# Edge windows set by ScalarE, small chains and DMA issues reordered, the end of one convolution moved behind the next

### What does this kernel compute?

```python
x = x + conv3x3(gn(x), W0) + b0          # A: zero padding
x = x + newton_schulz_inverse(gn(x), 5)  # B: X = X (2I - W X) on each 128x128 channel
x = x + circular_conv3x3(gn(x), W2)      # C: an FFT product, which is a circular convolution
x = x + conv3x3(gn(x), W3)               # D: zero padding, last row and column of the result are zero
```

### What does the change do?

It does eight things. (1) Each of A and D has its two edge windows set by an ACT activation in `high_parts` (first and last group), no longer by VectorE in `win_stats_2`. (2) In the middle cycles `win_mean` of A stands between the two squares of round 0, `win_stats_2` of A ahead of the first V step, `win_var` and the square root one power earlier. (3) In cycle 0 x1(1) is stored and loaded ahead of the stores of x2(0). (4) The row statistics' products of C(0) stand among the transposes of cycle 1. (5) In the last cycle the statistics and weights of D(6) come later in round 1, its last two groups run behind C(7), and the first data groups of C(7) are made ahead of them. (6) The first group of every convolution multiplies by the rounded weights first, with separate waits for the rounded data, the rest of the data and the rest of the weights. (7) With `split` the rest of the data of group 0 is made between the two parts of the weights. (8) x(0) and x(1) are issued by three queues (SyncE 0 and 1, ScalarE 2 and 5, GpSimd 3 and 4).

```diff
@@ win_stats_2
-            first = dve.tensor_scalar(c.win[:, 0, :], c.win[:, 0, :], edge_keep[:, 0:1], col(c, ADD), ...)
...
-                last_window(dve, c).then_inc(c.s_fix, 1)
+                if is_tail(c, b):
+                    dve.wait_ge(c.s_out, at(NG, b))
+                dve.tensor_copy(col(c, OUTB), col(c, MEAN)).then_inc(c.s_fix, 1)
@@ high_parts
+            if c is not cC and g in (0, NG - 1):
+                e, k = (0, 0) if g == 0 else (1, NBLK - 1)
+                act.activation(c.win[:, k, :], c.win[:, k, :], ACT.Identity, bias=col(c, ADD + e),
+                               scale=edge_keep[:, e:e + 1]).then_inc(c.s_edge, 1)
+                act.wait_ge(c.s_edge, at(2, b, e + 1))
@@ conv_weights
             link(dve.tensor_copy(c.w[:, 0, :], c.scaled[:, :]))
+            if split:
+                low_parts(dve, c, b, 0)
             dve.tensor_tensor(c.w[:, 1, :], ...).then_inc(c.s_w, 1)
@@ conv_group
+            if g == 0:
+                for dx in range(TAPS):
+                    tap(0, 0, dx)
+                pe.wait_ge(c.s_dl, at(NG, b, 1))
+                for dx in range(TAPS):
+                    tap(0, 1, dx)
+                pe.wait_ge(c.s_w, at(1, b, 1))
+                for dx in range(TAPS):
+                    ins = tap(1, 0, dx)
@@ sp_cycle
+            if not prev:
+                store_x1(sp, i + 1)
+                load_x1(sp, i + 1)
             store_x2(sp, i, 0)
             store_x2(sp, i, 1)
-            if nxt:
+            if nxt and prev:
...
-                store_y(sp, i - 1)
+                store_y(sp, i - 1, range(NG if nxt else NG - 2))
@@ pe_norms
+                if isinstance(b, int) and b == 1 and ch == 0:
+                    row_mean(pe, st_C, sC_bn, sC_sum, 0)
+                if isinstance(b, int) and b == 1 and ch == 1:
+                    row_var(pe, st_C, dev_C, sC_bn, sC_sum, 0)
@@ pe_square, pe_cycle
+                if mean and s == 1:
+                    win_mean(pe, *mean)
...
-            pe_square(pe, i, 0)
-            if prev and nxt:
-                win_mean(pe, cA, i + 1)
+            pe_square(pe, i, 0, (cA, i + 1) if prev and nxt else None)
             pe_power(pe, i, 0, 1)
-            pe_power(pe, i, 0, 2)
             if prev and nxt:
                 win_var(pe, cA, i + 1)
+            pe_power(pe, i, 0, 2)
@@ pe_end
-                conv_group(pe, cC, i, g, (cD, i - 1))
+                conv_group(pe, cC, i, g, (cD, i - 1, NG - 2))
+            for g in (NG - 2, NG - 1):
+                pe.wait_ge(cC.s_out, at(NG, i, g + 1))
+                conv_group(pe, cD, i - 1, g, None)
@@ act_cycle
+                if not nxt and g == 3:
+                    high_parts(act, cC, i, 0)
+                    high_parts(act, cC, i, 1)
@@ act_end
+            conv_out(act, cD, i - 1, NG - 2)
+            conv_out(act, cD, i - 1, NG - 1)
             win_sqrt(act, cD, i)
@@ dve_cycle
                 win_stats_1(dve, cA, i + 1, 2, 3)
+                win_stats_2(dve, cA, i + 1)
             dve_step(dve, i, 0, 0, 0)
-            if middle:
-                win_stats_2(dve, cA, i + 1)
             dve_step(dve, i, 0, 0, 1)
@@ block.sync, block.scalar
-            for g in SP_X:
+            for g in SP_X01:
                 load_x(sp, 0, g)
...
+            for g in ACT_X01:
+                load_x(act, 0, g)
+            for g in ACT_X01:
+                load_x(act, 1, g)
```

More of the change, by code:

```diff
@@ L152, in __init__ @@
                 self.s_sd = sem(f"sqrt_{name}_ready")
-                self.s_fix = sem(f"win_{name}_fixed")
+                self.s_fix = sem(f"win_{name}_mean_ready")
+                self.s_edge = sem(f"win_{name}_edge_set")
                 self.s_w = sem(f"w_{name}_ready")
@@ L170, in __init__ @@
                 self.s_stat, self.s_sum, self.s_ve, self.s_sd = own.s_stat, own.s_sum, own.s_ve, own.s_sd
+                self.s_edge = own.s_edge
                 self.s_fix, self.s_w, self.s_dh, self.s_dl = own.s_fix, own.s_w, own.s_dh, own.s_dl
@@ L242, in build @@
         s_y_pool = sem("y_stored_by_pool")
-        s_first, s_last = sem("first_window_fixed"), sem("last_window_fixed")
         s_tail = [sem(f"last_win_D{p}_loaded") for p in range(3)]
@@ L249, in build @@
         SP_X, POOL_X = (0, 1, 2, 5), (3, 4)
+        SP_X01, ACT_X01 = (0, 1), (2, 5)
         SP_Y, POOL_Y = (0, 2, 4, 5), (1, 3)
@@ L409, in col @@
             return c.col[0:rows, j:j + n]
-        NWIN_1, NWIN_2, NWIN_3 = 3, 8, 3
+        NWIN_1, NWIN_2, NWIN_3 = 3, 7, 3
         NWIN = NWIN_1 + NWIN_2 + NWIN_3 + 2
@@ L466, in win_stats_2 @@
             link(dve.tensor_scalar(col(c, NEG), col(c, MEAN), -1.0, None, ALU.mult))
[L467 to L472, removed]
             if c is not cD:
-                link(dve.tensor_tensor(col(c, OUTB, rows=OP), col(c, MEAN, rows=OP), bias[:, :], ALU.add))
-            else:
[L476 to L480, removed]
-                last_window(dve, c).then_inc(c.s_fix, 1)
+                dve.tensor_tensor(col(c, OUTB, rows=OP), col(c, MEAN, rows=OP), bias[:, :], ALU.add)\
+                    .then_inc(c.s_fix, 1)
+            else:
+                if is_tail(c, b):
+                    dve.wait_ge(c.s_out, at(NG, b))
+                dve.tensor_copy(col(c, OUTB), col(c, MEAN)).then_inc(c.s_fix, 1)
             assert link.n == NWIN_1 + NWIN_2
-        def last_window(dve, c):
-            return dve.tensor_scalar(c.win[:, NBLK - 1, :], c.win[:, NBLK - 1, :], edge_keep[:, 1:2],
-                                     col(c, ADD + 1), ALU.mult, ALU.add)
         def win_stats_3(dve, c, b):
@@ L495, in win_stats_3, with win_weights, conv_weights @@
             half_rsqrt(dve, link, col(c, INV), col(c, VE), col(c, SD), col(c, T1))
-        def win_weights(dve, c, b):
-            conv_weights(dve, Chain(dve, c.s_chain, NWIN, b, NWIN - 2), c, b, col(c, INV))
-        def conv_weights(dve, link, c, b, inv):
+        def win_weights(dve, c, b, split=False):
+            conv_weights(dve, Chain(dve, c.s_chain, NWIN, b, NWIN - 2), c, b, col(c, INV), split)
+        def conv_weights(dve, link, c, b, inv, split):
             if c is not cA1:
@@ L526, in high_parts @@
                     act.wait_ge(cA.s_acc, at(NG, b + 2, g + 1))
+            if is_tail(c, b) and g == 0:
+                act.wait_ge(s_tail[0], 16 * n_tail[0])
             if is_tail(c, b) and g == 2:
@@ L530, in high_parts @@
                 act.wait_ge(s_tail[2], 16 * n_tail[2])
-            if is_tail(c, b) and g == 5:
-                act.wait_ge(s_last, 1)
+            if is_tail(c, b):
+                act.wait_ge(c.s_acc, at(NG, b - 1, g + 1))
             if g == 0:
                 act.wait_ge(c.s_fix, at(1, b, 1))
-                if c is not cA1:
+                if c is not cA1 and not is_tail(c, b):
                     wait(act, c.s_acc, at(NG, b))
@@ L612, in conv_group @@
             if g == 0:
-                pe.wait_ge(c.s_w, at(1, b, 1))
-            pe.wait_ge(c.s_dl, at(NG, b, g + 1))
+                if c is cC:
+                    pe.wait_ge(s_chainC, at(perRC, b, perRC))
+                else:
+                    pe.wait_ge(c.s_chain, at(NWIN, b, NWIN))
+                pe.wait_ge(c.s_dh, at(NG, b, 1))
+            else:
+                pe.wait_ge(c.s_dl, at(NG, b, g + 1))
             if c is cC:
@@ L621, in conv_group, with tap @@
             elif prev is not None:
[L622 to L628, removed]
+                pe.wait_ge(prev[0].s_out, at(NG, prev[1], (prev[2] if len(prev) > 2 else NG) - 1 + g))
+            def tap(wp, dp, dx):
+                return pe.matmul(conv_ps[g % 2][0:OP, 0:kn, :], c.w[:, wp, dx * OP:(dx + 1) * OP],
+                                 c.d[:, dp, k0:k0 + kn, dx:dx + W],
+                                 start=(wp, dp, dx) == (0, 0, 0), stop=(wp, dp, dx) == (1, 0, TAPS - 1))
+            if g == 0:
[7 more added lines that the diff above has]
+                    ins = tap(1, 0, dx)
+            else:
+                for dx in range(TAPS):
+                    tap(0, 0, dx)
+                    tap(0, 1, dx)
+                    ins = tap(1, 0, dx)
             ins.then_inc(c.s_acc, 1)
@@ L753, in products, with pe_square @@
             ins.then_inc(done, 1)
-        def pe_square(pe, b, r):
+        def pe_square(pe, b, r, mean=None):
             for s in range(2):
                 ch = 2 * r + s
+                if mean and s == 1:
+                    win_mean(pe, *mean)
                 pe.wait_ge(s_R0, at(NCHK, b, ch + 1))
@@ L805, in pe_cycle @@
             pe_square(pe, i, 1)
+            pe_power(pe, i, 1, 1)
             if not nxt:
                 win_mean(pe, cD, i - 1)
-            pe_power(pe, i, 1, 1)
             pe_power(pe, i, 1, 2)
+            pe_power(pe, i, 1, 3)
             if not nxt:
                 win_var(pe, cD, i - 1)
-            pe_power(pe, i, 1, 3)
             pe_apply(pe, i, 1, 1)
@@ L817, in pe_cycle @@
             pe_apply(pe, i, 1, 3)
```

(64 more changed lines are left out.)

### Where does the old version spend its time?

One profiled execution on the slowest core, in us unless ns is written; L12 is line 12 of the kernel. 1 busy time (PEld: TensorE's weight loads), 2 busy tenths in 40 slices (PEclk: granted clock), 3 DMA queues, 4 the chain that ended last, 5 costly groups with the idle time before them and its releaser, 6 DMA issues.

```text
span 671.5 us, 12714 instructions
## 1 busy us (share of the span) xinstructions
PE 595.3 (89%) x3880; PEld 504.8 (75%) x3880; DVE 534.4 (80%) x1510; ACT 342.4 (51%) x681; POOL 188.1 (28%) x283
## 2 busy tenths in 40 slices
PE   0596976999998999989998999999999999897755
PEld 0375975788878887879878887889878887896544
DVE  2887566799888898899888998899889978497560
ACT  0254525564467447555457347555556447632432
POOL 6020440044214240244114241334014131430202
PEclk9998996999999999999999999999999999997878
DMA  5151043227233344326414534425424323402332
GB/s 155 58 153 47 30 145 104 62 42 213 93 98 90 99 147 144 104 49 192 140 51 91 148 126 122 112 63 179 133 60 106 103 96 103 96 33 67 106 94 62
DMA packets 85859, 69.07 MB, mean 103 GB/s; under 512 B 7886, under 2 KB 77166, under 8 KB 84910
## 3 DMA queue, kind: packets, MB, share of 16 engines
q1 hardware_dynamic: 82366, 63.98, 33.6%
q0 software_dynamic: 3456, 4.63, 2.7%
HBM read 31.84 MB, written 25.30 MB: 85 GB/s over the span
## 4 chain that ended last, share of the span: by engine, by line
PE 62%; DVE 14%; issue 10%; SPq 4%; DMA 4%; ACT 4%; POOL 1%; DVEq 0%; POOLq 0%; ACTq 0%
PE conv_ps L626 36%; PE V_ps L752 12%; PE R_ps L752 7%; PE R_ps L717 3%; SPq L274 3%; DVE V L1022 2%; DMA x<-x_dram 2%; DMA win_A<-x 1%; ACT U L869 1%; DVE col_A L474 1%; PE V_ps L734 1%; DVE st L565 1%; PE conv_ps L734 1%; DMA win_D<-out_C 1%; DVE VT L1028 1%
## 5 line engine op out<-in xcount | busy, mean ns | idle before, releaser
L626 PE MATMUL conv_ps<-d_C,w_C 128*96 128x512 f32 (+1 forms) x486 | 112.4, 389 | 7.6 <-POOL d_C L658 6.2
L626 PEld LDWEIGHTS conv_ps<-d_C,w_C 128*96 128x96 f32 x486 | 76.1, 166 | 39.1 <-issue 7.6
L626 PE MATMUL conv_ps<-d_A,w_D 128*96 128x512 f32 (+1 forms) x432 | 102.0, 387 | 3.5 <-DVE w_D L508 3.5
L626 PE MATMUL conv_ps<-d_A,w_A 128*96 128x512 f32 (+1 forms) x378 | 87.5, 386 | 3.7 <-DVE d_A L515 3.7
L1224 POOL TENSOR_TENSOR RC<-RY 128x512 f32<-128x512 f32 x32 | 40.5, 1287 | 174.7 <-ACT RY L863 174.7
L626 PEld LDWEIGHTS conv_ps<-d_A,w_D 128*96 128x96 f32 x432 | 66.0, 164 | 26.8 <-DVE w_D L508 3.6
L658 POOL TENSOR_TENSOR d_C<-d_C,ones_all 128x8 fp32r<-128x8 f32 (+1 forms) x96 | 23.2, 277 | 197.8 <-DVE d_C L515 197.8
L626 PEld LDWEIGHTS conv_ps<-d_A,w_A 128*96 128x96 f32 x378 | 58.6, 165 | 25.4 <-DVE w_A L508 3.7
L647 ACT ACTIVATE out_D<-conv_ps,col_D 96x508 f32<-96x508 f32 (+1 forms) x48 | 30.8, 642 | 70.7 <-PE conv_ps L626 70.3
L647 ACT ACTIVATE out_C<-conv_ps,col_C 96x512 f32<-96x512 f32 (+1 forms) x48 | 31.1, 648 | 61.1 <-PE conv_ps L626 61.1
L752 PE MATMUL R_ps<-RY 128*128 128x128 f32 x512 | 61.4, 278 | 0.4 <-ACT RY L863 0.4
(11 more groups left out here) (183 smaller groups left out, 1166.2 us busy)
## 6 DMA issues: line engine op xcount, KB each, us to landing
win_C<-rows_dram SPq DMA_DIRECT2D x40, 256.0 KB, 4.1
x<-x_dram SPq DMA_DIRECT2D x16, 512.0 KB, 4.3
rows_dram<-x SPq DMA_DIRECT2D x32, 256.0 KB
y<-out_D SPq DMA_DIRECT2D x160, 48.0 KB
win_D<-out_C SPq DMA_DIRECT2D x7, 1056.0 KB, 6.8
x_dram<-out_A SPq DMA_DIRECT2D x35, 192.0 KB, 2.8
win_A<-x SPq DMA_DIRECT2D x84, 64.0 KB
win_A<-x POOLq DMA_DIRECT2D x56, 64.0 KB, 2.8
```

What stands on the lines that cost most here:

```text
L626: ins = pe.matmul(conv_ps[g % 2][0:OP, 0:kn, :], c.w[:, wp, dx * OP:(dx + 1) * OP], c.d[:, dp, k0:k0 + kn, dx:dx + W], start=n == 0, stop= ...
```

### How long did it take before?

| what | value |
|---|---|
| time, median of 3 | 674.72 us (672.36 to 674.86) |
| profiled execution | 673.51 us, its span 671.5 us |
| TensorE busy | 595.3 us, 89% of the span |
| VectorE busy | 534.4 us, 80% |
| ScalarE, GpSimd busy | 342.4 us, 51%; 188.1 us, 28% |
| mean DMA rate | 103 GB/s |
| chain that ended last | PE 62%, DVE 14%, issue 10% |

### What did the forecast say?

TensorE was taken to bound the kernel, so only its idle time counts: 9 + 4 + 4 + 3 + 2 = 22 us, less 2 for waits surfacing elsewhere, gives 654.5 us, 8 times in 10 between 646 and 664 us.

### What happened to the run time?

Run time went down by 3.3%.

The kernel after takes 651.82 us (median of 4 runs, 649.04 to 653.21), the kernel before beside it 673.89 us (4 runs). The ratio is 0.9669, 95% interval 0.963 to 0.9708: 3.3% faster. TensorE's matmuls are busy for as long as before (595.3 us before); what went is idle time.

The account below looks back on a forecast made before the run.

Parts of the forecast that it names:

- waits that would surface elsewhere: Whole kernel: 2 us taken off the 22 us of gains for waits appearing in other places.
- the start: Wait for the first mean: eight loads instead of 14 save some 3 us, edges and weights' order 1 us: 4 us.
- the middle cycles: TensorE's wait for the V step: edges gone and chain moved save 1.5 us in each of six cycles: 9 us.
- cycle 0: x1(1), issued some 7 us earlier, no longer holds TensorE 3.7 us; with C(0)'s products moved: 4 us.
- the end: Last cycle: 3 us net from D(6)'s groups, C(7)'s earlier start and weights' order, plus 2 us from D(6)'s chain.
- the forecast's fourth microsecond: Start: 1 us from the edges and the weights' order, beside some 3 us from fewer loads.
- D(6)'s last two groups filling the gap ahead of D(7): End, 640 to 650 us: about 3 us of work fills TensorE's 5.9 us idle gap.
- D(6)'s chain leaving the V steps: Last cycle: moving this chain out of the V steps gains 2 us more.
- The order of the weights: End: the weights' order gives 1 us back against D(7)'s mean coming 1 us later.
- The way to no gain: Earlier mean product holds second square 2 us in six cycles, late stores hold the end: 678 us; slower, chance 0.04.
- D(6)'s late stores: End: D(7)'s first output must wait for them; in the no-gain case they hold the end.

### Why the total came out, and which of its terms did not

The forecast was 654.5 us, from 22 us of gains less 2 for waits that would surface elsewhere (taken from 674.72 us, these 20 us give 654.7); measured were 651.8 us, 22.1 us less than the 673.9 us of the kernel before, timed beside it. The two profiled executions are 20.4 us apart, as the one after is the slowest of its four. In them the start, up to the last store of x1(0), brought 0.6 us where 4 were forecast, the middle cycles 11.0 where 9 were, cycle 0 3.3 for 4 and the end 5.5 for 5. That a start put too high and a middle put too low nearly cancel is luck. A wait did surface elsewhere, but in a place that the forecast had not looked at, and it was worth more than the 2 us (below).

**The main cause: a small VectorE chain that stood beside GpSimd's additions.** The forecast took 9 us for TensorE's wait of up to 1.7 us in each middle cycle. A's statistics stood between VectorE's two V steps, where beside GpSimd's additions the two edge writes took 1.31 and 1.25 us and the output bias 1.24 (0.34, 0.35 and 0.15 us ahead of them), so the second V step came late and TensorE waited for it. That is the mechanism: between C(0) and C(6) 11.0 us went, 1.8 us in each of six cycles and over half of the 20.4 us, and the waits for V (10.6 us) are gone. The forecast named the edges and the place of the chain together; either alone is enough. Moving the chain ahead of the V steps, with the edges left on VectorE, takes the kernel before from 674.0 to 663.6 us; giving the edges to ScalarE and leaving the chain in its place gives 663.5; and the kernel after with the chain put back takes 650.9. The stretch from C(0) to C(6), 446.2 us before, takes 434.4 to 435.8 us in all three and 435.2 us in the kernel after, so its gain is this one wait.

**The start: the step that failed.** The forecast read 14 load issues on one queue as the bound and took 3 us for eight. VectorE began its statistics at 15.30 us before and at 15.33 after, and with two queues again the kernel takes 651.8 us. The chain of waits had shown the issues and a last transfer of 4.4 us; earlier issue only stretched that transfer to 7.85 us. The transfers bound it: the DMA engines moved 182 to 203 GB/s from 2 to 15 us in both kernels, and a part of that was x(1), issued early and not needed before 28 us. Holding x(1) until x(0) is in completes x(0) at 12.4 us. The Trainium skill bears on this in "DMA: Bandwidth & Descriptors", section "Issuing engines are not separate DMA queues": transfers issued by different engines run on the same 16 DMA engines, and issuing from several at once saves only the time of issuing. The rows agree: in the kernels traced x(0) is complete at 14.9 to 15.2 us with two queues and at 14.4 to 15.2 with three. What did come is the forecast's fourth microsecond, for the edges and the weights' order. TensorE's wait ahead of A(0) is 3.7 us before, 3.3 with the edges alone on ScalarE and 2.0 after. The last store of x1(0), at 40.9 us before and 40.3 in the profile after, is at 39.2 to 39.9 us in six other kernels with the same start, so the start brought 0.6 to 1.7 us.

**Cycle 0: right.** The forecast took 4 us for x1(1) and C(0)'s products; 3.3 us went there. With x1(1) stored late again the kernel takes 654.9 us, 3.1 us more, and TensorE waits 2.6 us for VectorE's VT again. C(0)'s moved products were not tried alone; little is left for them.

**The end: the sum right, its parts wrong.** The forecast took 3 us net, mainly for D(6)'s last two groups filling the gap ahead of D(7), and 2 us for D(6)'s chain leaving the V steps. 5.5 us went, but not there. With the two groups back ahead of C(7) the kernel takes 650.5 us, no more than the 651.8 with them moved: there they fill a wait for C(7)'s padding columns instead, which is 4.8 us with the groups moved and 1.5 us with them back. With D(6)'s statistics and weights in their old places as well it takes 651.7 us, and from C(6) to D(7) still 84.9 us, 5.2 us less than before. So nearly all of the gain is of what that kernel keeps: the edges on ScalarE (0.5 us of it alone), the rounded weights first, C(7)'s first data groups made earlier, and the first half of C(7)'s row statistics, which the full change also makes earlier and the short diff doesn't show. The last two were not tried alone, so which of them gave the larger share stays open. The order of the weights, priced at 1 us here, is real: with the weights complete before any product of any convolution the kernel takes 655.0 us, 3.2 us more, and TensorE's waits ahead of A(0) and D(7) grow from 2.0 us each to 3.3 and 3.2.

**What was not foreseen: the same contention, made anew.** The forecast named it for A's chain and didn't look where D(6)'s would land. Before, VectorE's second V step stood behind that chain; after, the chain itself stands beside GpSimd's six additions. Five operations of 0.16 to 0.23 us take 1.16 to 1.19 us each, and TensorE stands 3.4 us at the variance product; in the profile its granted clock is then 0.50 of full speed in 587 to 593 us. With GpSimd's sums cut to one column per matrix the kernel takes 646.5 us, 5.3 us less, clear of the noise. With the chain moved past GpSimd's work, and nothing left out, it takes 648.9 us; that is within the noise of 651.8, but in its trace the operations are quick and TensorE waits 0.2 us at that product.

**The way to no gain** that the forecast named, the earlier mean product holding the second square, did not come: in a middle cycle the mean product ran at 343.74 us, directly behind the first square's products, and the next followed at 343.88. Nor did D(6)'s late stores hold the end: D(7)'s first output waited 1.07 us for them, and D(7) took 13.4 us, 13.2 before.

### What carries over to other kernels?

Ask of every chain of small VectorE operations what GpSimd does at that moment, and put it before or behind that work: here its place was worth as much as taking its largest operations away. When a queue of issues ends in a transfer, look at the transfer rate before adding queues; if the rate is already level, hold back what isn't needed yet. The gains of two remedies for one wait aren't added, and work moved to fill one gap is taken from another that it may have filled as well.

### What did the runs show of the hardware?

- VectorE operations on one or two columns took 1.16 to 1.19 us while GpSimd ran tensor additions of 128 by 512 between SBUF tensors, and 0.16 to 0.23 us with those cut short; just one went through for each GpSimd instruction of 1.25 us. GpSimd's own pairs kept their 2.48 to 2.51 us. VectorE's V steps, whose first input is in PSUM, were not slowed: in the kernel before, four took 1.12 us ahead of GpSimd's work in a cycle and 1.11 us beside it. The Trainium skill gives a rule for this in "SBUF — State Buffer", section "Who interferes with whom": a VectorE instruction with two SBUF inputs contends with a GpSimd instruction that reads SBUF, and one with at most one such input, outside its two-port modes, doesn't. The operations with two SBUF inputs (1.18 us) and the V steps agree; one with a single SBUF tensor and a column as its scalar took 1.16 us.
- Behind the wait of 3.4 us TensorE's granted clock fell to 0.50, its 1.2 GHz level, in the kernel after, and a set of 16 products took 3.76 us. The wait doesn't bring this every time: it fell to 0.50 in six kernels traced, but in the one with the weights complete first it stayed at 1.00 behind the same 3.4 us, and the same products took 2.03 us, as in the kernel without the wait.
- A load of 64 KB took 7.85 us to land with three queues issuing and 5.04 us with x(1) held back, with the DMA engines at 188 to 203 GB/s from 2 to 10 us in both.
